# A fused attention block on one core: rounding of W2 and next-batch tiles moved to other steps, and a written-out ending

### What is the reference?

```python
def attn(hidden_states, ...):                      # hidden_states = xn
    q = apply_rope(rmsnorm(heads(hidden_states @ Wq + bq), qn_w), pos)
    w_cmp = softmax((hidden_states @ Wcmp + bcmp).reshape(Bq, C, 4), axis=-1)      # groups of 4 rows
    entries = einsum('bcr,bcrh->bch', w_cmp, hidden_states.reshape(Bq, C, 4, HID))
    ck = apply_rope(rmsnorm(entries @ Wk + bk, kn_w), block_ends)
    cv = entries @ Wv + bv
    sc = where(causal, q @ ck * scale, NEG)
    # softmax over the 8 largest of each row, times cv          -> ctx_sparse
    lk = apply_rope(rmsnorm(heads(hidden_states @ Wlk + blk), kn_w), pos)
    lv = heads(hidden_states @ Wlv + blv)
    # softmax over a band of 128 keys back, times lv            -> ctx_local
    merged = (ctx_sparse + ctx_local) * 0.5
    return merged @ Wo + bo

def ffn(input1, input2, scale, scale1):            # input1 = xn, input2 = W2
    q1 = (input1 * scale).astype(FP8)
    q2 = (input2 * scale1).astype(FP8)
    return (q1 / scale) @ (q2 / scale1)

x = x + attn(xn, ...) + ffn(xn, input2, scale, scale1)
```

### What was edited?

The rounding of the four blocks of W2 begins at steps 5, 8, 10 and 13 instead of 2, 3, 4 and 5, from three slots of `xt` instead of the two of `ini`. The tiles of batch 1 start at step 14 and then every six steps, instead of at step 9 and every seven; their FFN products move with them. The low half of the first Wo is made by DVE at the end of step 4 instead of early in step 5, ahead of which stands the low half of the second compressed-key block (`lo_ck`). The transposes of P and the products with cv use all 128 rows of the last block; before, they used 68, 96 or 128. The main loop ends after step 511, and what is left of the units follows in a written-out sequence for each engine; there the last unit's Wo product goes to bank `bQK` instead of `bY`.

```diff
 def tile_base(t):
-    return t - AHEAD if t < 8 else 64 * (t // 8 - 1) + 9 + 7 * (t % 8)
+    return t - AHEAD if t < 8 else 14 + 6 * (t - 8) if t < 16 else 64 * (t // 8 - 1) + 9 + 7 * (t % 8)
...
+W2_STEPS = (5, 8, 10, 13)
...
+        def out_of(u):
+
+            return bQK if u == NU - 1 else bY
...
             def load_w2(kt):
-                if kt >= 2:
-                    e.wait_ge(S["c8"], kt - 1)
-                e.dma_start(ini[:, kt % 2, :], W2[kt * 128:(kt + 1) * 128, :]).then_inc(S["d_i%d" % (kt % 2)], 16)
+                e.wait_ge(S["et"], kt % 3 + 6)
+                if kt >= 3:
+                    e.wait_ge(S["c8"], kt - 2)
+                e.dma_start(xt[:, kt % 3 + 1, :], W2[kt * 128:(kt + 1) * 128, :]).then_inc(S["d_u%d" % (kt % 3)], 16)
...
-                if 0 <= s < KT:
-                    load_w2(s)
+                if s + 2 in W2_STEPS:
+                    load_w2(W2_STEPS.index(s + 2))
...
                 for n, k in enumerate(pblocks(u)):
-                    r = last_rows(u) if k == pblocks(u)[-1] else 128
-                    last = e.transpose(bP[h][0:r, n * 128:(n + 1) * 128], P[:, u % 2, h, k * 128:k * 128 + r], ident)
+                    last = e.transpose(bP[h][:, n * 128:(n + 1) * 128], P[:, u % 2, h, k * 128:(k + 1) * 128], ident)
...
-                        r = last_rows(u) if n == i // 4 else 128
-                        e.matmul(bVC[:, 256:512], cv[0:r, b % 2, n, :], pt[0:r, :, c], start=n == 0, stop=False)
+                        e.matmul(bVC[:, 256:512], cv[:, b % 2, n, :], pt[:, :, c], start=n == 0, stop=False)
...
             def out_proj(u, h):
+                bank = out_of(u)
                 if h == 0:
                     e.wait_ge(S["lo_c"], u + 1)
-                    e.wait_ge(S[free["Y"][0]], free["Y"][1])
+                    if u == NU - 1:
+                        e.wait_ge(S["raw"], NU)
+                    else:
+                        e.wait_ge(S[free["Y"][0]], free["Y"][1])
...
-            for s in range(LAST):
+            for s in range(NU):
...
+            n = NU - 1
+            for h in range(2):
+                scores(n - 1, h)
+            tr(n)
+            for h in range(2):
+                values(n - 3, h)
+            for h in range(2):
+                turn_p(n - 2, h)
+            for h in range(2):
+                scores(n, h)
+            for h in range(2):
+                out_proj(n - 4, h)
+            proj_v(n)
+            for h in range(2):
+                turn_p(n - 1, h)
+            for h in range(2):
+                values(n - 2, h)
+            for h in range(2):
+                out_proj(n - 3, h)
+            for h in range(2):
+                values(n - 1, h)
+            for h in range(2):
+                turn_p(n, h)
+            for h in range(2):
+                out_proj(n - 2, h)
+            for h in range(2):
+                values(n, h)
+            for h in range(2):
+                out_proj(n - 1, h)
+            for h in range(2):
+                out_proj(n, h)
...
-                if 2 <= s < 2 + KT:
-                    cast_w2(s - 2)
+                if s in W2_STEPS:
+                    cast_w2(W2_STEPS.index(s))
+            n = NU - 1
+            hi_qk(n)
+            for h in range(2):
+                exp_8(n - 1, h)
+            for h in range(2):
+                exp_s(n - 1, h)
+            hi_c(n - 3)
+            for h in range(2):
+                exp_l(n - 1, h)
+            for h in range(2):
+                put_p(n - 2, h)
+            put_v(n)
+            for h in range(2):
+                exp_8(n, h)
+            for h in range(2):
+                exp_s(n, h)
+            for h in range(2):
+                exp_l(n, h)
+            hi_c(n - 2)
+            for h in range(2):
+                put_p(n - 1, h)
+            hi_c(n - 1)
+            for h in range(2):
+                put_p(n, h)
+            hi_c(n)
...
                 for q, c in enumerate(CHUNKS):
-                    if c[0] == "o" and c[3] == s - 1:
+                    if c[0] == "o" and c[3] == s - 1 and c[1]:
                         lo_wo(q)
...
+                if s == 4:
+                    for q, c in enumerate(CHUNKS):
+                        if c[:2] == ("o", 0):
+                            lo_wo(q)
...
-                if 3 <= s < 3 + KT:
-                    excess(s - 3)
-                    rejoin(s - 3)
+                if s - 1 in W2_STEPS:
+                    excess(W2_STEPS.index(s - 1))
+                    rejoin(W2_STEPS.index(s - 1))
...
+            n = NU - 1
+            for u in (n - 1, n):
+                mask_max(u, 0)
+                mask_cmp(u)
+                max8(u, 0)
+                mask_max(u, 1)
+                max8(u, 1)
+                neg_max(u)
+                if u < n:
+                    lo_qk(n)
+                    lo_c(n - 3)
+                strike(u, 0)
+                strike(u, 1)
+                sum_8(u)
+                inverse(u)
+                if u == n - 1:
+                    add_out(n - 4)
+            lo_c(n - 2)
+            add_out(n - 3)
+            lo_c(n - 1)
+            add_out(n - 2)
+            lo_c(n)
+            add_out(n - 1)
+            add_out(n)
...
-                if 4 <= s < 4 + KT:
-                    quant_nan(s - 4)
+                if s - 2 in W2_STEPS:
+                    quant_nan(W2_STEPS.index(s - 2))
```

More of the change, by code:

```diff
@@ L69, in pblocks @@
     return ([0] if u % 8 == 0 else [0, 1]) + ([2] if u % 8 < 4 else [2, 3])
-def last_rows(u):
-    return 128 if u in (0, 1, 4) else max(68, width(u) - 128 * (u % 8 // 4))
 def unit_at(s, lag):
@@ L276, in rows_loaded @@
             else:
-                e.wait_ge(S["d_i%d" % (t % 2)], 16 * ((t - 8) // 2 + 3))
+                e.wait_ge(S["d_i%d" % (t % 2)], 16 * ((t - 8) // 2 + 1))
         def slot8(t):
@@ L402, in load_w2 @@
             def load_w2(kt):
-                if kt >= 2:
-                    e.wait_ge(S["c8"], kt - 1)
-                e.dma_start(ini[:, kt % 2, :], W2[kt * 128:(kt + 1) * 128, :]).then_inc(S["d_i%d" % (kt % 2)], 16)
+                e.wait_ge(S["et"], kt % 3 + 6)
+                if kt >= 3:
+                    e.wait_ge(S["c8"], kt - 2)
+                e.dma_start(xt[:, kt % 3 + 1, :], W2[kt * 128:(kt + 1) * 128, :]).then_inc(S["d_u%d" % (kt % 3)], 16)
             def load_ini(t):
-                if t < 10:
-                    e.wait_ge(S["c8"], KT)
-                else:
+                if t >= 10:
                     e.wait_ge(S["d_is"], 16 * (t - 9))
@@ L637, in out_proj @@
                 a, al = ch[:, u % 2, h, :], cl[:, u % 2, h, :]
-                e.matmul(bY[:, :], a, woh[:, h, :], start=h == 0, stop=False)
-                e.matmul(bY[:, :], a, wol[:, h, :], start=False, stop=False)
-                last = e.matmul(bY[:, :], al, woh[:, h, :], start=False, stop=h == 1)
+                e.matmul(bank[:, :], a, woh[:, h, :], start=h == 0, stop=False)
+                e.matmul(bank[:, :], a, wol[:, h, :], start=False, stop=False)
+                last = e.matmul(bank[:, :], al, woh[:, h, :], start=False, stop=h == 1)
                 if h == 1:
@@ L858, in cast_w2 @@
             def cast_w2(kt):
-                e.wait_ge(S["d_i%d" % (kt % 2)], 16 * (kt // 2 + 1))
+                e.wait_ge(S["d_u%d" % (kt % 3)], 16 * (kt // 3 + 1))
                 if kt:
                     e.wait_ge(S["qd"], kt)
-                e.activation(a8[:, NT, :], ini[:, kt % 2, :], ACT.Copy, scale=isc[:, 1:2], saturate=False)
-                e.activation(b8[:, NT, :], ini[:, kt % 2, :], ACT.Copy, scale=isc[:, 3:4], saturate=False).then_inc(S["c8"], 1)
+                e.activation(a8[:, NT, :], xt[:, kt % 3 + 1, :], ACT.Copy, scale=isc[:, 1:2], saturate=False)
+                e.activation(b8[:, NT, :], xt[:, kt % 3 + 1, :], ACT.Copy, scale=isc[:, 3:4], saturate=False).then_inc(S["c8"], 1)
             def diagonal(t):
@@ L1088, in add_out @@
                     e.wait_ge(S["bo"], u // 64 * 8 + u % 8 - 7)
-                e.tensor_tensor(a, bY[:, :], a, ALU.add).then_inc(S["acc"], 1)
+                e.tensor_tensor(a, out_of(u)[:, :], a, ALU.add).then_inc(S["acc"], 1)
             def lo_wo(q):
@@ L1110, in normalise @@
                     e.wait_ge(S["et"], t - XR + 1)
+                if 9 <= t < 12:
+                    e.wait_ge(S["c8"], KT)
                 e.tensor_scalar(xs, rows(t), st[:, t % 2, 6:7], st[:, t % 2, 9:10], ALU.subtract, ALU.mult).then_inc(S["xn"], 1)
@@ L1169, in init @@
                 if t < 8:
-                    e.wait_ge(S["d_i%d" % (t % 2)], 16 * (t // 2 + NTT // 2 - 1))
+                    e.wait_ge(S["d_i%d" % (t % 2)], 16 * (t // 2 + NTT // 2 - 3))
                 else:
@@ L1325, in normalise_p @@
             def normalise_p(u, h):
-                C, top_ = width(u), 128 * (u % 8 // 4) + last_rows(u)
+                C, top_ = width(u), 128 * (u % 8 // 4 + 1)
                 if h == 0 and C < top_:
```

### What did one profiled run look like?

One profiled execution on the slowest core, in us unless ns is written; L12 is line 12 of the kernel. 1 busy time (PEld: TensorE's weight loads), 2 busy tenths in 40 slices (PEclk: granted clock), 3 DMA queues, 4 the chain that ended last, 5 costly groups with the idle time before them and its releaser, 6 DMA issues.

```text
span 2545.3 us, 54963 instructions
## 1 busy us (share of the span) xinstructions
PE 2509.3 (99%) x15320; PEld 2220.3 (87%) x15320; DVE 1975.3 (78%) x6309; ACT 1658.7 (65%) x4674; POOL 1540.3 (61%) x2702
## 2 busy tenths in 40 slices
PE   6999999999999999999999999999999999999998
PEld 5788888888888888888888888888888888888887
DVE  6887788888877777778777777877777777777775
ACT  4667666766666666667666666666666666666665
POOL 5776776776666555555556555555555655555554
PEclk8999999999999999999999999999999999999999
DMA  4432233323341221212432212212134212112201
GB/s 118 162 104 80 87 117 105 121 87 108 131 137 43 88 88 59 88 58 72 134 113 96 80 51 88 88 59 88 63 133 146 71 55 84 49 65 79 82 8 51
DMA packets 170595, 224.94 MB, mean 88 GB/s; under 512 B 18098, under 2 KB 89268, under 8 KB 170292
## 3 DMA queue, kind: packets, MB, share of 16 engines
q1 hardware_dynamic: 169716, 221.16, 26.2%
q10 hardware_dynamic: 576, 0.26, 0.1%
HBM read 158.44 MB, written 62.91 MB: 87 GB/s over the span
## 4 chain that ended last, share of the span: by engine, by line
PE 74%; DMA 0%; POOL 0%; issue 0%; SPq 0%; ACT 0%; DVE 0%; ACTq 0%; POOLq 0%; DVEq 0%
PE bQK L550 7%; PE bQK L551 7%; PE bQK L552 7%; PE bVC L626 6%; PE bP L607 6%; PE bVC L623 5%; PE bY L638 4%; PE bVC L566 4%; PE bVC L568 4%; PE bVC L567 4%; PE bY L639 4%; PE bY L640 4%; PE bT L576 3%; PE bS L598 3%; PE bS L597 3%; PE bS L596 3%
## 5 line engine op out<-in xcount | busy, mean ns | idle before, releaser
L1346 POOL TENSOR_TENSOR t<-raw,tB 128x128 f32<-128x128 f32 x512 | 226.8, 464 | 631.6 <-DVE raw L981 631.2
L830 ACT ACTIVATE ch<-bVC,blT 128x128 fp32r<-128x128 f32 x512 | 160.4, 364 | 521.2 <-PE bVC L626 520.9
L1300 POOL TENSOR_TENSOR r<-ss,mh 128x4 f32<-128x4 f32 x256 | 290.8, 1136 | 265.8 <-DVE ss L998 265.7
L550 PE MATMUL bQK<-wh,xh 128*128 128x512 f32 x1024 | 427.8, 418 | 0.8 <-DVE raw L981 0.8
L551 PE MATMUL bQK<-wl,xh 128*128 128x512 f32 x1024 | 403.7, 394 | 0.0
L552 PE MATMUL bQK<-wh,xl 128*128 128x512 f32 x1024 | 403.3, 394 | 0.0
L1026 DVE CUSTOM_DVE_ANT_0 P<-bS,cst 128x256 f32<-128x256 f32 (+1 forms) x512 | 203.3, 397 | 157.1 <-PE bS L598 156.6
L566 PE MATMUL bVC<-wh,xh 128*128 128x256 f32 x1024 | 310.6, 303 | 0.6 <-DVE cl L1075 0.6
L797 ACT ACTIVATE P<-P,nm,r 128x256 f32<-128x256 f32 (+1 forms) x512 | 295.1, 583 | 0.0
L1075 DVE SCALAR_TENSOR_TENSOR cl<-bVC,blT,ch 128x128 fp32r<-128x128 f32 x512 | 155.6, 345 | 177.6 <-ACT ch L830 175.8
L568 PE MATMUL bVC<-wh,xl 128*128 128x256 f32 x1024 | 289.5, 283 | 0.0
(11 more groups left out here) (150 smaller groups left out, 6943.3 us busy)
## 6 DMA issues: line engine op xcount, KB each, us to landing
wh<-kept SPq DMA_DIRECT2D x144, 256.0 KB, 4.0
wl<-kept SPq DMA_DIRECT2D x144, 256.0 KB, 4.4
kept<-wh SPq DMA_DIRECT2D x48, 256.0 KB, 3.1
kept<-wl SPq DMA_DIRECT2D x48, 256.0 KB, 3.4
woh<-kepto SPq DMA_DIRECT2D x48, 256.0 KB, 3.4
wol<-kepto SPq DMA_DIRECT2D x48, 256.0 KB, 3.9
ini<-in_hidden_states SPq DMA_DIRECT2D x24, 256.0 KB, 4.5
xs<-xsh SPq DMA_DIRECT2D x24, 256.0 KB, 2.5
```

The costliest lines, as they stand in the source:

```text
L550: e.matmul(bQK[:, :], a, b, start=kt == 0, stop=False)
L1300: e.tensor_tensor(r4[:, u % 4], ss[:, u % 4], mh[:, 0:4], ALU.pow).then_inc(S["r4"], 1)
```

### How long did it take before?

| | |
|---|---|
| time, median of 3 | 2547.36 us (2545.92 to 2548.57) |
| the profiled execution | 2547.14 us, of which the span is 2545.3 us |
| TensorE (PE) busy | 2509.3 us, 99% of the span |
| VectorE (DVE) busy | 1975.3 us, 78% |
| ScalarE (ACT) busy | 1658.7 us, 65% |
| GpSimd (POOL) busy | 1540.3 us, 61% |
| DMA | 224.94 MB, mean 88 GB/s |

### Did it help?

Change in run time: -0.38%.

| | before | after |
|---|---|---|
| time, median | 2547.78 us | 2538.14 us |
| ratio to before | | 0.9962, 95% interval 0.9949 to 0.9975 |
| span of the profiled execution | 2545.3 us | 2536.9 us |
| PE busy | 2509.3 us | 2503.8 us |

Both medians are of the runs that were made together. The change makes the kernel 9.6 us faster; 2539.4 us was forecast, in a range of 2535.5 to 2543.5 us.

What follows compares the result with a forecast made beforehand. PE was taken to bound the kernel, busy for 99% of the span. Gains of 5 us in steps 4 and 5 and 3 us at the ending sum to 8 us: 2547.4 - 8 = 2539.4 us, range 2535.5 to 2543.5 us.

Steps and rivals of the forecast that it cites:

- PE bounds the kernel, and only its idle time and low clock can move: Whole kernel: PE is busy for 99% of the span and its work stays the same, so only idle and low-clock time move.
- The transposes over full rows: Transposes of P: 270 to 272 ns whether the last block has 68, 96 or 128 columns, so full rows cost nothing.
- Steps 4 and 5: 80 to 100 us: shorter waits for `lo_ck` and the low half of Wo, plus part of the clock's cost, gain 5 us.
- the low clock at 2 us: After PE's idle time in 80 to 100 us: granted clock 0.66 on average, its cost estimated at 2 us.
- W2 at steps 8, 10 and 13 and tiles every six steps: Lands where DVE is busy for about 80% and PE lists almost no wait, so nothing was added.
- such stalls, four of 3 us: Steps 6 to 60: W2's rounding and denser tiles bring stalls, each followed by a low clock, giving 2551 us; slower 0.04.
- The ending: Last units: scores pulled ahead and an own bank for the last product leave about 2 us of waits, gaining 3 us.
- this clock, at 1.6 us: In the ending PE runs at 0.68 of the clock for 5 us, costing about 1.6 us more.

### Why was the prediction right in its sum, and wrong in one step?

Stages are told here by when VectorE writes the projections of a unit, of which there are 256, one begun in each step. The kernel became 9.6 us faster (2547.78 to 2538.14 us), and the main cause is that the rounding of W2 left steps 2 to 4. With it put back alone the kernel took 2549.81 us, as slow as the kernel before, and PE waited 5.01 us for the second compressed-key block, where the changed kernel waits 0.4 us.

**PE bounds the kernel, and only its idle time and low clock can move: right.** PE is busy for 2503.8 of 2536.9 us after the change. The transposes over full rows took 272 ns as before, so they cost nothing, as forecast. From unit 70 to 255 all seven traces with full rows took 1779.7 us and the one of the kernel before 1780.6 us; no run undid the full rows alone, so whether these 0.9 us are theirs stays open.

**Steps 4 and 5, forecast as a gain of 5 us: right in mechanism, too small.** The traces gain 7.88 us from unit 3 to unit 6. The forecast, which rounded PE's 5.5 us of idle time there to 5.6 us and put the low clock at 2 us, left 1 us of the wait for the keys and part of the clock's cost standing. In fact PE's idle time shrank by 5.1 us, which leaves 2.8 us for the clock: the wait for the keys shrank from 2.4 to 0.4 us, the one for the low half of Wo went from 2.1 us to nothing, and the granted clock of that stretch went from 0.66 to 1.00: once the two waits went, PE did not fall to the low level there at all. With the split of Wo put back behind the keys (2541.23 us), the stage lost only 1.7 us, so the moved W2 work gives 6.2 us by itself and the sooner split the rest. Whether the sooner split gains without the W2 move is open: with W2 early, and in its new slots, the split stood ahead of the keys and the stage took 35.05 us, longer than the 32.97 us of before.

**W2 at steps 8, 10 and 13 and tiles every six steps, forecast to cost nothing: wrong.** From unit 6 to unit 70 the changed kernel is 3.1 us slower than before (627.33 against 624.20 us). The step that failed is the reading that an engine busy for about 80%, in a stretch where PE lists almost no wait, takes more work for free. What counted was not the mean load but which step the tiles fall on. The tiles now begin every six steps from 14, and two of them (at 20 and 44) need a load that stands in SyncE's queue behind two Wo loads that hold it for about 11 us, and in the step in which they begin VectorE also rejoins the halves of the tile before. VectorE idled 1.75 and 1.04 us for the tile, its low half of Wo was late, and PE waited 1.65 and 1.05 us. A third wait of 0.9 us, at step 13, came from a small VectorE instruction that took 1.28 us beside a GpSimd split. With the tile loads issued one step sooner and nothing else changed, all three waits were gone and the stage took 623.79 us; the median was 2536.50 us against 2537.67 us for the changed kernel beside it, with intervals that overlap, so this verdict rests on the traces. With the tiles at their old steps and W2 at 5, 7, 8 and 10 (2541.16 us) there was no such wait either, but then the first tile met W2's rounding, and PE lost 6.3 us between units 8 and 13. The forecast did name such stalls, four of 3 us, as the way to 2551 us; what came was three waits of 3.6 us together, with 3.1 us of loss.

**The ending, forecast as a gain of 3 us: about right in size, by two causes that were taken as one.** It gained 3.95 us in the traces. The forecast left 2 us of PE's waits there; 0.9 of 3.7 us is left. With the old ending put back into the changed kernel (2541.94 us) it was 2.25 us longer than the new one: that is what the new order gives. The other 1.7 us is the low clock in the profiled execution of the kernel before, which the same sequence with the same waits (2.8 and 0.9 us) did not meet in the trace with the old ending put back. The forecast took this clock, at 1.6 us, as a fixed part of the ending. Whether the kernel before meets it each time is open: there is one trace of it, and its last blocks have fewer rows.

The Trainium skill ("TensorE: Matmul & The Clock Gate", section "What's actually happening") tables a half and a full level of the clock, and says that one kernel shows a different number of slow matmuls, at its start, from run to run. The trace of the kernel before agrees with the first: around 96 us starts of 512-column matmuls lie 0.43 us apart, and 0.23 us at the full clock. The second would fit the 1.7 us between the two traces of the old ending, but no kernel here shows both.

**The sum** of 8 us came near the 9.6 us between the medians and the 8.4 us between the spans by luck: the undersized terms (2.9 and 0.95 us too small) and the left-out loss (3.1 us) nearly cancelled. What is left, 1.2 us more ahead of unit 3 and 0.9 us less from unit 70 to 255, nearly cancels too; the first is smaller than the scatter, since six executions whose program is the same up to there differ by up to 3.1 us in it.

### What carries over to other kernels?

When work is moved off a busy step, look at each step that it lands on: what stands ahead of it in each engine's program and in the issuing engine's queue, above all a transfer that waits for its buffer. A mean busy share of 80% says nothing on that. Put a load ahead of any load that may block in the same queue; that one line took 3.3 us off the stage here, more than the 2.25 us that the new order of the ending gave. Compare two traces stage by stage: the part before unit 3 alone scattered by 3.1 us, nearly as much as that one line was worth. And count the low clock after a wait as a cost that goes with the wait when it is long, but as one that may or may not be there when it is about 2 us.

### What did the runs show of the hardware?

- PE's granted clock fell in one execution after a wait of 2.0 us for the turned P (0.80 and 0.63 in the next two stretches of 3 us) and stayed at 1.00 in another with the same wait and the same sequence of instructions, of which a few had more rows. After a single wait of 2.1 us, in step 5 with the late Wo split, it stayed at 1.00 too. Around a wait of 5.0 us, with W2 rounded early, it was 0.73 over 10 us.
- A VectorE instruction on 128x4 elements took 1.28 us when it began 0.02 us after a GpSimd tensor_tensor of 1.29 us, and 0.20 us when it came ahead of it. The Trainium skill ("SBUF — State Buffer", section "Who interferes with whom") says that a VectorE instruction with two inputs in SBUF contends with a GpSimd instruction that reads SBUF, and calls the port pair that they share an exclusive lock. The first trace agrees: both instructions ended at 156.8 us.
- Two Wo loads, one of which waited for its buffer, held SyncE's queue for 11.07 us, and a tile load behind them, whose own issue takes 0.46 us, began only then, at 234.33 us. Put ahead of them it was issued at 217.62 us.
